# Window attention with the exponential behind the transpose, and mixing rounds written out in a row

## The chip, the core and the metric

The kernel runs on one core of one Trainium2 chip. The metric is the device time of one execution in microseconds, as the median of several. In each kernel's profile, one execution is recorded instruction by instruction; the span is the time from its first to its last instruction.

## What is computed

The input is 32 images of 48 channels, 56x56 tokens, in float32. First comes a convolutional attention block with windows, then on the same tokens a Fourier mixing block and a feed-forward block:

```python
xn = _bn(x, gamma1, beta1)                       # statistics over the whole batch
q, k, v = (_windows(t) for t in jnp.split(_conv1x1(xn, qkv_w, qkv_b), 3, axis=1))
attn = softmax(einsum('bhnqd,bhnkd->bhnqk', q, k) * scale)      # 64 windows of 49 tokens, 4 heads of 12
x = shortcut + _conv1x1(_unwindows(einsum('bhnqk,bhnkd->bhnqd', attn, v)), proj_w, proj_b)
x = x + _conv1x1(gelu(_conv1x1(_bn(x, gamma2, beta2), mlp_w1, mlp_b1)), mlp_w2, mlp_b2)
t = _to_tokens(x)
t = t + fourier_mixer(_ln_t(t))   # fft over tokens, complex gate with relu, inverse fft
t = t + quantised_ffn(_ln_t(t))   # products of values rounded to fp8 e5m2, sums in f16
```

## The kernel before

The kernel has three stages, each a block with its own instruction list for every engine; between engines only semaphores order the work. The order within an engine is written out by hand.

The first stage takes the statistics of x. The second is the attention. It works on 128 groups (`GROUPS`): a group u is one row of eight windows in two images, 392 tokens on each of 2x64 partitions, and `e` is the number of its buffer. Two groups make one turn of a loop on each engine. The parts of a group, with their helpers:

- ScalarE normalises the loaded tokens of group u+2 into windows (`normalise`, L440), reading them with a stride.
- TensorE multiplies them with the weights of q and k (`project_qk`, L520) and v (`project_v`, L529). ScalarE copies the results from PSUM with masks (`evac_q` L453, `evac_k` L458, `evac_v` L466).
- TensorE makes the scores in two halves b (`scores`, L545). VectorE takes each row's maximum (L624) and subtracts it (L627) into the tile probs, 98 partitions (two heads of 49 queries), 16 times 49 keys, each padded with zeros to 64. ScalarE takes the exponential in place (`exps`, L472), one instruction for each half.
- TensorE transposes probs in four parts t (`transposes`, L556), four windows each, into two PSUM banks used in turn; VectorE copies each part to probsT (`evac_probs`, L636). A part may be transposed only when the part two before it has been copied.
- One group later (`attend`) TensorE makes the denominators (L569) and the attention output (L578) from probsT and v. ScalarE inverts the denominators by logarithm and exponential (`invert`, L478, L480), in the same bank as the v product; VectorE multiplies (L643); TensorE projects (`project_out`, L590), VectorE adds the bias (`bias_out`, L649), GpSimd adds the residual (L426) and issues the store (L430). VectorE's bn_stats follows (L657).

The third stage is the mixing, in rounds. `rounds` calls `body(f, m, t)` with three pairs of images at once: f is in the MLP and the first Fourier products, m in the gate and the inverse, t in the feed-forward. Two rounds stand ahead of a loop of fourteen, `with eng.Fori(1, PAIRS - 1)`, and two behind it. In a loop the pair's number is in a register, and the values waited for are worked out by register instructions. A round starts on TensorE with the second Fourier product of m (`dft2`, tile dft), whose result ScalarE scales (L881) and VectorE combines (L1223, L1227). It ends with the first Fourier product of f (`dft1`, tile mixer_in), which ScalarE copies out last (L985), and on VectorE and GpSimd with residual additions (L1280, L833). All matmuls of this stage carry the line of one helper, L1007.

## Time and profile before

| what | value |
|---|---|
| median of 3 runs | 3499.88 us (3499.41 to 3508.11) |
| the profiled execution | 3500.97 us, its span 3499.3 us |
| PE busy in the span | 3005.8 us, 86% |
| DVE busy | 2335.3 us, 67% |
| ACT busy | 2341.3 us, 67% |
| POOL busy | 790.6 us, 23% |
| mean granted TensorE clock | 0.975 |

PE is TensorE's matmul side and PEld its weight loads, DVE is VectorE, ACT ScalarE, POOL GpSimd. The busy shares are means over stages that differ: the tenths of forty slices of the span show VectorE at nine tenths or more in most slices of the attention stage and at four to seven in the mixing, TensorE at eight or nine in both. In a timeline row, "x8" is the number of merged instructions, and the bracket gives the idle time of the engine ahead of them and what ended it. An f32 matmul is recorded as two passes, a transpose as one, so counts are twice those of the source for products. "issue" as a releaser means that the profile shows nothing that the engine waited for.

### The profile page before, as it was taken

How to read it: one execution, taken by the hardware profiler on the slowest of the kernel's cores; microseconds unless marked ns; L12 is line 12 of the kernel's file. 1: busy time of each engine (PE TensorE's matmuls, PEld its weight loads, DVE VectorE, ACT ScalarE, POOL GpSimd, SP SyncE). 2: the span in 40 equal slices, each digit the busy share in tenths (PEclk: the TensorE clock that was granted, in tenths of full speed). 3: DMA queues.
4: the chain of work that ended last, by engine and by line, in shares of the span. 5: the costliest groups of instructions: out<-in, count | busy, mean ns of one | idle time of the engine just before them, and what ended most of it. 6: DMA issues, size and time to landing. Idle time of an engine off the chain costs nothing.

```text
span 3499.3 us, 124535 instructions
## 1 busy us (share of the span) xinstructions
PE 3005.8 (86%) x48232; PEld 2183.9 (62%) x48232; DVE 2335.3 (67%) x4434; ACT 2341.3 (67%) x4433; POOL 790.6 (23%) x837
## 2 busy tenths in 40 slices
PE   0089999999999978998998998998988989989987
PEld 0067777777777736765766756656656657566574
DVE  3479999999899934557457466465474574664666
ACT  0077787887877845667577577576576675775764
POOL 3012222222222230222212212212222222122123
PEclk9999999999999988999999999999999999999997
DMA  6722222222222210010010010010000100100000
GB/s 119 120 53 56 52 57 56 53 57 55 53 57 55 52 31 14 4 29 18 14 29 14 18 29 9 23 29 4 28 24 8 29 16 16 29 13 19 19 6 25
DMA packets 146022, 121.96 MB, mean 35 GB/s; under 512 B 106016, under 2 KB 139808, under 8 KB 144032
## 3 DMA queue, kind: packets, MB, share of 16 engines
q1 hardware_dynamic: 137504, 98.03, 12.8%
q0 software_dynamic: 8192, 19.28, 1.7%
q8 instruction: 241, 3.95, 0.5%
q14 instruction: 85, 0.70, 0.1%
HBM read 78.70 MB, written 38.54 MB: 34 GB/s over the span
## 4 chain that ended last, share of the span: by engine, by line
PE 35%; ACT 13%; issue 8%; DVE 5%; POOL 2%; ACTq 1%; DVEq 0%; DMA 0%; POOLq 0%; SPq 0%
PE bank L1007 35%; ACT var_rstd L866 2%; ACT gate_t L881 2%; POOL two_periods L828 2%; ACT gate_u L890 2%; ACT ffn_y L908 1%; DVE gated L1237 1%; ACT squares L858 1%; DVE tokens_front L1252 1%; ACT mixer_out L900 1%; DVE gate_t L1227 1%; ACT mlp_hidden L852 1%; ACT mlp_in L846 1%; ACT var_rstd L869 1%; DVE ffn_hidden L1263 1%
## 5 line engine op out<-in xcount | busy, mean ns | idle before, releaser
L472 ACT ACTIVATE probs<-probs 98x784 f32<-98x784 f32 x256 | 223.5, 873 | 201.9 <-DVE probs L627 200.5
L1007 PEld LDWEIGHTS bank<-constants,dft 113*96 113x96 f32 x2112 | 229.3, 177 | 167.5 <-issue 120.7
L805 POOL TENSOR_TENSOR out_chunk<-tokens_tail,ffn_o 128x448 f32<-128x448 f32 x112 | 116.8, 1043 | 885.7 <-DVE ffn_o L1268 885.7
L556 PE MATMUL bank<-constants,probs 98*113 98x98 f32 x2048 | 274.8, 277 | 36.8 <-DVE probsT L636 36.2
L1007 PE MATMUL bank<-constants,dft 113*96 113x98 f32 x2112 | 238.8, 263 | 73.9 <-issue 58.1
L1321 DVE COPY dft<-bank 128x462 f32<-128x462 f32 x128 | 82.0, 641 | 317.4 <-PE bank L1007 317.4
L881 ACT ACTIVATE gate_t<-bank,weights 96x245 f32<-96x245 f32 (+1 forms) x448 | 218.1, 540 | 113.2 <-PE bank L1007 112.9
L426 POOL TENSOR_TENSOR x_mid_group<-proj_out,x_residual 128x392 f32<-128x392 f32 x128 | 129.8, 1014 | 705.6 <-DVE proj_out L649 704.0
L636 DVE COPY probsT<-bank 113x392 f32<-113x392 f32 x512 | 263.8, 557 | 35.8 <-PE bank L556 35.8
L624 DVE TENSOR_REDUCE max<-bank 98x16 f32<-98x784 f32 x256 | 248.4, 970 | 46.5 <-PE bank L545 46.5
L556 PEld LDWEIGHTS bank<-constants,probs 98*113 98x113 f32 x2048 | 232.1, 178 | 65.3 <-DVE probsT L636 55.2
L1007 PE MATMUL bank<-mlp_in,weights 64*128 64x448 f32 (+1 forms) x672 | 228.0, 596 | 44.7 <-DVE tokens_front L1252 27.4
L627 DVE TENSOR_TENSOR probs<-bank,max 98x784 f32<-98x784 f32 x256 | 249.9, 976 | 21.5
L1007 PEld LDWEIGHTS bank<-constants,mixer_out 98*33 98x33 f32 x6144 | 202.3, 156 | 91.1 <-DVE idft L1273 44.4
L858 ACT ACTIVATE squares<-bank 128x448 f32<-128x448 f32 x224 | 120.5, 538 | 194.2 <-PE bank L1007 194.2
L545 PE MATMUL bank<-k,q 64*98 64x98 f32 x4096 | 231.8, 256 | 1.5 <-ACT k L458 1.5
L1007 PEld LDWEIGHTS bank<-wa,gated 96*98 96x98 f32 x2112 | 201.3, 173 | 48.1 <-DVE gate_t L1227 41.7
L545 PEld LDWEIGHTS bank<-k,q 64*98 64x98 f32 x4096 | 202.1, 163 | 46.0 <-issue 37.5
L1007 PE MATMUL bank<-constants,mixer_out 98*33 98x49 f32 x6144 | 217.3, 227 | 12.5 <-DVE idft L1273 6.7
L1205 DVE SCALAR_TENSOR_TENSOR two_periods<-bank,constants,var_rstd 128x448 f32<-128x448 f32 x112 | 76.6, 684 | 225.8 <-ACT var_rstd L869 225.8
L1007 PE MATMUL bank<-wa,gated 96*98 96x48 f32 x2112 | 208.8, 255 | 17.8 <-DVE gate_t L1227 16.0
L1007 PE MATMUL bank<-squares,constants 128*128 128x448 f32 x448 | 205.0, 551 | 12.2 <-ACT var_rstd L866 12.1
(127 smaller groups left out, 6876.4 us busy)
## 6 DMA issues: line engine op xcount, KB each, us to landing
x_stats_in<-x_dram SPq DMA_DIRECT2D x32, 588.0 KB, 10.5
x_group<-x_dram SPq DMA_DIRECT2D x256, 73.5 KB, 2.5
x_residual<-x_dram SPq DMA_DIRECT2D x256, 73.5 KB, 1.9
x_mid<-x_mid_group POOLq DMA_DIRECT2D x256, 73.5 KB, 2.1
xmid_chunk<-x_mid SPq DMA_DIRECT2D x224, 84.0 KB, 2.0
out_dram<-out_chunk SPq DMA_DIRECT2D x224, 84.0 KB, 1.9
weights<-weights_dram SPq DMA_DIRECT2D x1, 1121.0 KB, 5.1
constants<-constants_dram SPq DMA_DIRECT2D x1, 471.0 KB, 6.2
```

The source lines that it names most:

```text
L426: nc.gpsimd.tensor_tensor(xm[:, o, :], xt[:, o, :], res[:, e, :], ALU.add)\
L472: nc.scalar.activation(live, live, ACT.Exp, scale=SCALE).then_inc(exs.sem, 1)
L545: ins = nc.tensor.matmul(psum[0:2 * WT, 2 * b + r, n * 2 * WT:(n + 1) * 2 * WT], q[own, e, b, n, :, :].rearrange("p h t -> p (h t)"), k[ow ...
L556: ins = nc.tensor.transpose(T[r][PROW, n * 2 * WT:(n + 1) * 2 * WT], p[0:2 * WT, b, r, n, :, :].rearrange("p s t -> p (s t)")[:, PROW], c( ...
L624: nc.vector.tensor_reduce(top, src, AX.X, ALU.max).then_inc(mxs.sem, 1)
L627: nc.vector.tensor_tensor(p[0:2 * WT, b, :, :, :, 0:WT].rearrange("p r w s t -> p r (w s) t"), src, top.unsqueeze(3).to_broadcast([2 * WT, ...
L636: nc.vector.tensor_copy(pt[PROW, e, r, :, b, :, :].rearrange("p h w t -> p w h t"), T[r][PROW, 0:2 * W4 * WT].rearrange("p (w h t) -> p w ...
L805: nc.gpsimd.tensor_tensor(ob[:, k % 2, :], xb[:, tok], o16[:, k % 2, :], ALU.add)\
L858: nc.scalar.activation(sq[:, n % (LAG + 1), :], bank_of["xc" + ln, n][:, 0:CH], ACT.Square)\
L881: nc.scalar.activation(tr[:, n % TR, j, 0:cnt * N2].rearrange("p (k f) -> p k f", f=N2), xr[:, :, 0, :], ACT.Identity, bias=w(bi, slice(0, ...
L1007: return nc.tensor.matmul(dst, lhs, rhs, start=start, stop=stop)
L1321: nc.vector.tensor_copy(fa[:, :, s:s + cnt], bank_of["a", n][:, 0:cnt * 2 * K1] .rearrange("p (h k) -> p k h", h=cnt)).then_inc(a_s.sem, 1)
```

## The change

In the attention stage the exponential moves behind the transpose. VectorE's shifted scores are transposed as they are (the tile is now called shifted), all 128 columns of them, where 113 were transposed before. ScalarE takes the exponential of each transposed part while it takes it out of PSUM to probsT: four instructions of 113x392 in the place of two of 98x784, and `evac_probs` is gone. The padding rows now hold exp(0) = 1 instead of 0; the rows of v and of the ones that multiply them are zero. The normalisation moves from ScalarE to VectorE. The orders change: TensorE transposes parts 0 and 1 directly behind `attend`, parts 2 and 3 behind `project_v`; ScalarE inverts first, and takes parts 0 and 1 ahead of q and k, parts 2 and 3 between k and v. VectorE's loop has one turn less, its last two groups stand behind it. Semaphores are renamed to match. In the mixing stage the loop of fourteen rounds becomes fourteen rounds written out, on every engine.

```diff
@@ attention, ScalarE @@
-                def normalise(u, e):
-                    act.wait_ge(raw_in[e], 16 * (u - e) + 32)
-                    act.wait_ge(vps.sem, vps.done(u - 2))
-                    nc.scalar.activation(
-                        xg[:, e, :].rearrange("p (ww wi wj) -> p ww wi wj", ww=GW, wi=WS),
-                        raw[:, e, :].rearrange("p (wi wj ww) -> p ww wi wj", wi=WS, ww=GW),
-                        ACT.Identity, bias=bn_bias[0][:, :], scale=bn_scale[0][:, :]).then_inc(xg_s.sem, 1)
...
-                def exps(u, t):
-                    act.wait_ge(sub.sem, sub.done(u, t))
-                    live = p[0:2 * WT, t, :, :, :, 0:WT].rearrange("p r w s t -> p (r w s) t")
-                    nc.scalar.activation(live, live, ACT.Exp, scale=SCALE).then_inc(exs.sem, 1)
+                def exps(u, e, t):
+                    b, r = divmod(t, 2)
+                    act.wait_ge(tps.sem, tps.done(u, t))
+                    if t == 0:
+                        act.wait_ge(ops.sem, ops.done(u - 2))
+                    nc.scalar.activation(pt[PROW, e, r, :, b, :, :].rearrange("p h w t -> p w h t"),
+                                         T[r][PROW, 0:2 * W4 * WT].rearrange("p (w h t) -> p w h t", w=W4, h=2),
+                                         ACT.Exp, scale=SCALE).then_inc(exs.sem, 1)
...
-                def group(u, e, before=True, more=True, far=True):
-                    exps(u, 0)
+                def group(u, e, before=True, more=True):
                     if before:
                         invert(u - 1)
-                    exps(u, 1)
+                    exps(u, e, 0)
+                    exps(u, e, 1)
                     if more:
                         evac_q(u + 1, 1 - e)
                         evac_k(u + 1, 1 - e)
+                    exps(u, e, 2)
+                    exps(u, e, 3)
+                    if more:
                         evac_v(u + 1, 1 - e)
-                    if far:
-                        normalise(u + 2, e)
@@ attention, TensorE @@
                 def transposes(u, t):
                     b, r = divmod(t, 2)
-                    pe.wait_ge(exs.sem, exs.done(u, b))
-                    pe.wait_ge(ptsb.sem, ptsb.done(u, t - 2))
+                    pe.wait_ge(sub.sem, sub.done(u, b))
+                    pe.wait_ge(exs.sem, exs.done(u, t - 2))
                     for n in range(W4):
-                        ins = nc.tensor.transpose(T[r][PROW, n * 2 * WT:(n + 1) * 2 * WT],
-                                                  p[0:2 * WT, b, r, n, :, :].rearrange("p s t -> p (s t)")[:, PROW],
+                        ins = nc.tensor.transpose(T[r][:, n * 2 * WT:(n + 1) * 2 * WT],
+                                                  p[0:2 * WT, b, r, n, :, :].rearrange("p s t -> p (s t)"),
                                                   c("ident")[0:2 * WT, 0:2 * WT])
...
                     if before:
                         attend(u - 1, 1 - e)
+                    transposes(u, 0)
+                    transposes(u, 1)
                     if more:
                         project_qk(u + 1, 1 - e)
                         project_v(u + 1, 1 - e)
-                    for t in range(4):
-                        transposes(u, t)
+                    transposes(u, 2)
+                    transposes(u, 3)
                     if before:
                         project_out(u - 1)
@@ attention, VectorE @@
-                def evac_probs(u, e, t):
...
-                    nc.vector.tensor_copy(pt[PROW, e, r, :, b, :, :].rearrange("p h w t -> p w h t"),
-                                          T[r][PROW, 0:2 * W4 * WT].rearrange("p (w h t) -> p w h t", w=W4, h=2))\
-                        .then_inc(ptsb.sem, 1)
+                def normalise(u, e):
+                    dve.wait_ge(raw_in[e], 16 * (u - e) + 32)
+                    dve.wait_ge(vps.sem, vps.done(u - 2))
+                    nc.vector.tensor_scalar(
+                        xg[:, e, :].rearrange("p (ww wi wj) -> p ww wi wj", ww=GW, wi=WS),
+                        raw[:, e, :].rearrange("p (wi wj ww) -> p ww wi wj", wi=WS, ww=GW),
+                        bn_scale[0][:, :], bn_bias[0][:, :], ALU.mult, ALU.add).then_inc(xg_s.sem, 1)
...
                     if twice:
                         stats(u - 2, e)
-                    for t in range(4):
-                        evac_probs(u, e, t)
+                    if far:
+                        normalise(u + 2, e)
                     if before:
                         bias_out(u - 1, 1 - e)
@@ mixing rounds, all engines @@
                 body(0, None, None)
                 body(1, 0, None)
-                with eng.Fori(1, PAIRS - 1) as i:
+                for i in range(1, PAIRS - 1):
                     body(i + 1, i, i - 1)
                 body(None, PAIRS - 1, PAIRS - 2)
                 body(None, None, PAIRS - 1)
```

TensorE, in the attention loop, from the attention output to the projection out (L578 and L572 is the attention output, L520/L514 q and k, L529/L523 v, L556/L550 the transposes, L590/L584 the projection). Before:

```order
L578 MATMUL bank<-probsT,v 32x49 x32
L513 REGISTER_ALU
L514 REGISTER_ALU
L520 MATMUL bank<-xn_group,weights 64x196 x8
L529 MATMUL bank<-weights,xn_group 49x48 x16
L554 ISA
L556 MATMUL bank<-constants,probs 113x98 x8
L554 REGISTER_ALU
L556 MATMUL bank<-constants,probs 113x98 x4
L554 REGISTER_ALU
L556 MATMUL bank<-constants,probs 113x98 x4
L590 MATMUL bank<-attn_out,weights 64x196 x4
```

Now:

```order
L572 MATMUL bank<-probsT,v 32x49 x32
L547 REGISTER_ALU
L548 ISA
L550 MATMUL bank<-constants,shifted 128x98 x8
L507 REGISTER_ALU
L514 MATMUL bank<-xn_group,weights 64x196 x8
L523 MATMUL bank<-weights,xn_group 49x48 x16
L548 REGISTER_ALU
L550 MATMUL bank<-constants,shifted 128x98 x4
L548 REGISTER_ALU
L550 MATMUL bank<-constants,shifted 128x98 x4
L584 MATMUL bank<-attn_out,weights 64x196 x4
```

The first two parts of the transposes have moved ahead of q, k and v, and take 128 columns.

ScalarE, in the attention loop, from the v evacuation of one group (with the normalisation behind it before) to q and k of the next. Before:

```order
L466 COPY v<-bank 49x32x12 x2
L438 ISA
L439 REGISTER_ALU
L440 ACTIVATE xn_group<-x_group,bn_bias,bn_scale 128x392
L470 ISA
L472 ACTIVATE probs<-probs 98x16x49
L478 ACTIVATE recip<-bank 128x392
L480 ACTIVATE recip<-recip 128x392
L470 REGISTER_ALU
L472 ACTIVATE probs<-probs 98x16x49
L451 REGISTER_ALU
L453 ACTIVATE q<-bank,constants 128x8x49 x2
```

Now:

```order
L457 COPY v<-bank 49x32x12 x2
L471 REGISTER_ALU
L473 ACTIVATE recip<-bank 128x392
L475 ACTIVATE recip<-recip 128x392
L462 ISA
L465 ACTIVATE probsT<-bank 113x4x2x49
L462 REGISTER_ALU
L465 ACTIVATE probsT<-bank 113x4x2x49
L441 ISA
L442 REGISTER_ALU
L444 ACTIVATE q<-bank,constants 128x8x49 x2
L449 ACTIVATE k<-bank,constants 128x8x49 x2
```

Two exponentials stand ahead of v, the inversion comes first, and the exponentials read the bank into probsT.

TensorE at the end of a mixing round in the loop (mixer_in is the first Fourier product, dft the second; ISA and REGISTER_ALU rows work out and carry waits; what stands behind the branch is the round that follows the loop). Before:

```order
L1007 MATMUL bank<-constants,mixer_in 49x66 x14
L1004 REGISTER_ALU
L1007 MATMUL bank<-constants,mixer_in 49x66 x10
L1193 ISA
L759 REGISTER_ALU
L759 COMPARE_AND_BRANCH
L1007 MATMUL bank<-constants,dft 96x98 x5
L1007 MATMUL bank<-tokens_tail,constants 128x448
```

Now, between two rounds that were turns of the loop:

```order
L1006 MATMUL bank<-constants,mixer_in 49x66 x14
L1006 MATMUL bank<-constants,idft 48x64 x14
L1006 MATMUL bank<-constants,mixer_in 49x66 x80
L1006 MATMUL bank<-constants,dft 96x98 x5
L1006 MATMUL bank<-tokens_tail,constants 128x448
L1006 MATMUL bank<-constants,dft 96x98 x5
```

The way back (COMPARE_AND_BRANCH, to the first dft product of the loop) and the register instructions are gone; the next round's products follow directly.

## Rows read from the trace of the kernel before

**Rows 1.** Windows by round: length, busy of five engines, PEclk, DMA

```profile
1438.88:1572.64 133.76, 123.37 (x1606) 86.10 (x1607) 81.69 (x179) 93.73 (x190) 29.38 (x27) 0.99 0.07 20
1572.64:3347.95 1775.31, 1620.66 (x20879) 1131.09 (x20879) 1060.71 (x2327) 1214.42 (x2458) 381.48 (x351) 0.98 0.07 19
```

**Rows 2.** Timeline (start, us, operation, [idle before]): scores, second and last group

```profile
196.53 1.63 PE L545 MATMUL bank<-k,q 64*98 64x98 f32 x32
...
1231.37 1.80 PE L545 MATMUL bank<-k,q 64*98 64x98 f32 x32
```

**Rows 3.** Timeline of one attention period

```profile
705.71 1.80 PE L545 MATMUL bank<-k,q 64*98 64x98 f32 x32
...
706.70 0.98 DVE L624 TENSOR_REDUCE max<-bank 98x16 f32<-98x784 f32 x1 [0.22 <-PE bank L545]
...
707.45 0.87 PE L569 MATMUL bank<-probsT,constants 113*32 113x392 f32 x8
...
709.01 0.90 PE L520 MATMUL bank<-xn_group,weights 64*64 64x196 f32 x16
...
709.60 0.97 DVE L627 TENSOR_TENSOR probs<-bank,max 98x784 f32<-98x784 f32 x1
709.62 0.50 ACT L478 ACTIVATE recip<-bank 128x392 f32<-128x392 f32 x1
...
710.16 0.94 PE L529 MATMUL bank<-weights,xn_group 128*49 128x48 f32 x32 [0.26 <-ACT recip L478]
...
711.03 0.87 PEld L556 LDWEIGHTS bank<-constants,probs 98*113 98x113 f32 x8
711.03 1.03 PE L556 MATMUL bank<-constants,probs 98*113 98x98 f32 x8
...
711.38 1.05 ACT L453 ACTIVATE q<-bank,constants 128x392 f32<-128x392 f32 x2
711.73 1.02 DVE L636 COPY probsT<-bank 113x392 f32<-113x392 f32 x2
...
712.34 1.11 PE L556 MATMUL bank<-constants,probs 98*113 98x98 f32 x8 [0.27 <-DVE probsT L636]
713.01 1.04 DVE L636 COPY probsT<-bank 113x392 f32<-113x392 f32 x2 [0.26 <-PE bank L556]
713.26 0.97 ACT L466 COPY v<-bank 49x384 f32<-49x384 f32 x2
...
713.38 0.56 PE L590 MATMUL bank<-attn_out,weights 64*64 64x196 f32 x8
...
713.87 1.80 PE L545 MATMUL bank<-k,q 64*98 64x98 f32 x32
714.01 0.63 DVE L649 TENSOR_SCALAR proj_out<-bank,weights 128x392 f32<-128x392 f32 x1
```

**Rows 4.** Timeline in a mixing round: loads of 96 columns

```profile
1451.71 0.92 PEld L1007 LDWEIGHTS bank<-constants,dft 113*96 113x96 f32 x10 [1.04 <-issue]
```

**Rows 5.** Groups by line and form (count, busy us, mean ns, idle): attention, then the rounds

```profile
L440 ACT ACTIVATE xn_group<-x_group,bn_bias,bn_scale 128x392 f32<-128x392 f32 x97 | 107.3, 1106 | 2.5
...
L1280 DVE SCALAR_TENSOR_TENSOR tokens_tail<-two_periods,bn_offset_col,tokens_tail 128x448 f32<-128x448 f32 x91 | 112.4, 1303 | 14.7 <-ACT two_periods L980 14.7
```

**Rows 6.** TensorE's waits, thirteen rounds (us, times, longest); two boundaries, timeline

```profile
PE bank L1007 <- issue: 59.3, 21, 4.7
...
1451.72 1.08 PE L1007 MATMUL bank<-constants,dft 113*96 113x98 f32 x10 [0.89 <-ACT dft L985]
...
1455.85 0.46 DVE L1223 SCALAR_TENSOR_TENSOR gate_u<-bank,weights,gate_t 96x245 f32<-96x245 f32 x1
...
1863.46 1.50 PE L1007 MATMUL bank<-constants,dft 113*96 113x98 f32 x10 [4.29 <-issue]
...
1866.11 0.47 DVE L1223 SCALAR_TENSOR_TENSOR gate_u<-bank,weights,gate_t 96x245 f32<-96x245 f32 x1 [1.84 <-ACT gate_t L881]
```

**Rows 7.** DMA queues in thirteen rounds: packets, MB, share

```profile
q8 instruction: 196, 3.21, 0.8%
```

More of the change, by code:

```diff
@@ L226, in build @@
         sub = step("scores_shifted", 2, 2)
-        exs = step("probs_ready", 2, 2)
-        tps = step("probs_transposed", 4, 2)
-        ptsb = step("probsT_ready", 4, 2)
+        tps = step("shifted_transposed", 4, 2)
+        exs = step("probsT_ready", 4, 2)
         ops = step("attn_out_product", 1, 2)
@@ L382, in build @@
             v = sb("v", [128, 2, GW, 2, 2, 32], at=part)
-            p = sb("probs", [128, 2, 2, W4, 2, 64], at=part)
+            p = sb("shifted", [128, 2, 2, W4, 2, 64], at=part)
             mx = sb("max", [128, 2, 2, 2 * W4], at=part)
@@ L489, in group @@
                         evac_k(u + 1, 1 - e)
+                    exps(u, e, 2)
+                    exps(u, e, 3)
+                    if more:
                         evac_v(u + 1, 1 - e)
-                    if far:
-                        normalise(u + 2, e)
                 act.preload_act_table_set("natural_log_exp_and_others")
                 act.wait_ge(s_init2, 5)
-                normalise(0, 0)
-                normalise(1, 1)
                 evac_q(0, 0)
@@ L505, in _ @@
                 group(GROUPS - 3, 1)
-                group(GROUPS - 2, 0, far=False)
-                group(GROUPS - 1, 1, more=False, far=False)
+                group(GROUPS - 2, 0)
+                group(GROUPS - 1, 1, more=False)
                 invert(GROUPS - 1)
@@ L561, in attend @@
                 def attend(u, e, last=False):
-                    pe.wait_ge(ptsb.sem, ptsb.done(u))
+                    pe.wait_ge(exs.sem, exs.done(u))
                     pe.wait_ge(vsb.sem, vsb.done(u if last else u + 1))
@@ L629, in softmax_shift @@
                                             ALU.subtract).then_inc(sub.sem, 1)
-                def evac_probs(u, e, t):
-                    b, r = divmod(t, 2)
-                    dve.wait_ge(tps.sem, tps.done(u, t))
-                    if t == 0:
-                        dve.wait_ge(ops.sem, ops.done(u - 2))
-                    nc.vector.tensor_copy(pt[PROW, e, r, :, b, :, :].rearrange("p h w t -> p w h t"),
-                                          T[r][PROW, 0:2 * W4 * WT].rearrange("p (w h t) -> p w h t", w=W4, h=2))\
-                        .then_inc(ptsb.sem, 1)
+                def normalise(u, e):
[5 more added lines that the diff above has]
+                        bn_scale[0][:, :], bn_bias[0][:, :], ALU.mult, ALU.add).then_inc(xg_s.sem, 1)
                 def normalise_out(u):
@@ L657, in stats, with group @@
                     nc.vector.bn_stats(st2[:, bass.ds(u, 1), :], xm[:, e, :]).then_inc(mstat.sem, 1)
-                def group(u, e, before=True, twice=True):
+                def group(u, e, before=True, twice=True, far=True):
                     softmax_shift(u, 0)
@@ L671, in _ @@
                 dve.wait_ge(s_init2, 5)
+                normalise(0, 0)
+                normalise(1, 1)
                 group(0, 0, before=False, twice=False)
                 group(1, 1, twice=False)
-                with dve.Fori(0, GROUPS // 2 - 1) as j:
+                with dve.Fori(0, GROUPS // 2 - 2) as j:
                     for e in range(2):
                         group(2 * j + 2 + e, e)
+                group(GROUPS - 2, 0, far=False)
+                group(GROUPS - 1, 1, far=False)
                 normalise_out(GROUPS - 1)
```

## The prediction, made before the changed kernel ran

> **What bounds the kernel now.** I read the busy times by stage first, then for each stage one period in order of time, and then how the stages repeat. Two stages count. Attention is 128 groups; from the second to the last the scores start at 196.53 and at 1231.37 [rows 2], so 126 periods of 8.213 us. Most of the rest are the mixing rounds, of which thirteen in the loop alone take 1775.3 us [rows 1].
>
> Inside the period that starts at 705.71 [rows 3] VectorE is the engine that hardly rests: its idle time is 0.22 us ahead of the maxima and 0.26 us ahead of a copy, and its work by these rows is about 7.7 us: two maxima, two shifts, four copies of transposed probabilities, three smaller ones. TensorE follows it twice: 0.27 us for a VectorE copy before the second pair of transposes, 0.26 us for ScalarE's logarithm before the v product. It never waits long: TensorE is the next bound, and close. So what counts is how much TensorE time a period holds once these waits are gone.
>
> A mixing round lasts 1775.31 / 13 = 136.56 us in the loop [rows 1]. At each of the loop's 13 ways back TensorE stands still for 4.3 to 4.7 us "for issue": the row of waits has 59.3 us in 21 of them; two boundaries are shown in [rows 6].
>
> **Part 1, attention.** Off VectorE go four copies (two take 1.02 us, two 1.04 us [rows 3]), on it comes one normalisation of 128x392. Off ScalarE go two exponentials over 98x784 and the normalisation (1.106 us [rows 5]); on it come four exponentials over 113x392 that read PSUM. TensorE has the same products in another order, and transposes 128 columns in place of 113.
>
> TensorE's sum from starts to starts [rows 3]. Both scores 705.71 to 707.45: 1.74. Denominators and attention output to 709.01: 1.56. Every block that is followed without a wait is followed 0.06 to 0.07 us before its modelled end (707.45 against 705.71 + 1.80; 711.03 against 710.16 + 0.94; 713.87 against 713.38 + 0.56). So q and k take 0.90 - 0.07 = 0.83, v 0.87, each pair of transposes 1.03 - 0.07 = 0.96, the projection out 0.49. Together 1.74 + 1.56 + 0.83 + 0.87 + 1.92 + 0.49 = 7.41 us. The wider transposes: eight weight loads of 113 columns start over 0.87 us with some 0.18 for the last, (0.87 - 0.18) / 7 = 0.099 each; ten of 96 columns, (0.92 - 0.18) / 9 = 0.082 each [rows 3, 4]. Both are 0.86 to 0.88 ns for a column, so 15 columns more cost 13 ns, 16 times a period: +0.21 (between 0, if the moving side hides it, and 0.28, in proportion to a whole pair). That makes 7.62; I take 7.60.
>
> Does anyone come later than TensorE? Start s with the scores. The first shift ends at s + 2.97 in [rows 3] (two of the 0.98 operations behind a start at s + 0.99), the transposes start at s + 3.30. The second shift ends at s + 4.86, and the second pair starts at s + 6.0. ScalarE: the logarithm starts when the denominators are there (s + 2.6) instead of behind an exponential, so it is done at 3.1 and the v product at s + 5.2 no longer waits. First transpose done at s + 4.0 (711.03 to the copy at 711.73: 0.70), two exponentials to 5.0; q and k from 5.3 (0.90 behind the product's start at 4.36); by [rows 3] 1.88 from q's start to v's start (711.38, 713.26), between which two exponentials now stand. What these cost is not in the trace. The nearest row is the logarithm, also out of PSUM with 392 elements: 0.50. Other bound: the normalisation's 1.106, the one ScalarE row here with a permuted reading. I take 0.50. Then v ends at 5.3 + 1.88 + 1.0 + 0.97 = s + 9.15, and the next denominators, which need it, can start at 7.60 + 1.74 = s + 9.34: cover 0.19 us. VectorE: second shift 4.86, then attention output 0.57, statistics 0.56, normalisation, and the biased output which waits for the projection at s + 7.7. The normalisation's price on VectorE: from 0.63, the TENSOR_SCALAR of 128x392 of [rows 3], to 1.30, VectorE's dearest row of about that size (128x448, SBUF to SBUF [rows 5]); cover is 7.7 - 6.0 = 1.7, so it costs nothing at either end. It issues no DMA; the transfer that follows it has a period of slack, since it now goes out earlier.
>
> So the period is 7.60 in place of 8.213: 126 x 0.61 = **77 us less**. Bounds: 7.45 (waits between blocks a bit shorter, the columns hidden) and 7.75 (exponentials at 0.6, ScalarE last).
>
> **Part 2, rounds in a row.** Removed: 13 ways back, and register arithmetic ahead of waits. The second I put at nothing: it runs while the engine is busy with the instruction before (ScalarE's and VectorE's neighbours stand equally close in the loop and outside it). For the first the kernel shows its own counterpart: the round before the loop runs straight into it. There TensorE waits 0.89 us, for ScalarE, and goes on at 1451.72; VectorE then comes last, its gate work starts at 1455.85 without idle time, right behind its residual additions. In the loop TensorE waits 4.29 us and VectorE starts its gate work after 1.84 us of idle [rows 6]. So not all of the 4.3 us comes back: VectorE is busy with the residuals. The whole is read from the rounds: the one entered without a jump takes 133.76 us, those entered by one 136.56 [rows 1], 2.80 us, times 13 = **36 us less**. Bounds 2.3 and 3.5 a round: 30 to 45.
>
> The Trainium skill, "Runtime: NRT & Kernel Launch", section "Instruction fetch mechanics", says that a taken branch out of the window breaks the sequential prefetch and stalls for the fetch. By that rule alone the whole stall above 0.89 us would come back, 13 x 3.5 = 46 us, and the time would be ten lower than mine; that it is fetched again is in this trace: 196 packets of code for TensorE in thirteen rounds [rows 7]. It also means that a straight program fetches no more than the loop does.
>
> **The sum.** The profiled execution took 3500.97 us (span 3499.3, 1.7 around it), 1.1 above the median of 3499.88. 3501 - 77 - 36 = **3388 us**. With the bounds of both parts: 3501 - 96 - 45 = 3360 to 3501 - 58 - 30 = 3413.
>
> **Rivals.**
> (a) ScalarE becomes attention's last engine, or TensorE keeps small waits between the moved blocks: four exponentials at 0.65, or 0.3 us more in all. Against it: cover of 0.19 and 0.50 for the logarithm. For it: every term there is packed within 0.2 us. Period 7.9: 3501 - 39 - 36 = 3426 us.
> (b) The rounds give nothing: VectorE's residuals and GpSimd's behind them are late anyway, or straight code stalls as often elsewhere. For it: VectorE has only 1.84 us idle at the boundary. Against it: the round at 133.76. 3501 - 77 = 3424 us.
> (c) Slower: the exponentials, with their permuted writing, cost what the normalisation costs, 1.1 us. First two from s + 4.0 to 6.2, q and k only then, v at 6.2 + 1.88 + 2.2, its end at s + 11.25. The period is 11.25 - 1.74 = 9.5: 3501 + 126 x 1.3 - 36 = 3629 us. It decides from a period of 8.50 on, where the 36 us are used up. Against it: the copies of q and k write in the same runs of 49 and take 0.53 each [rows 3].
> (d) Neither part does what it says, 3501 us.
>
> **Chances.** Forecast 0.68, (a) 0.14, (b) 0.10, (c) 0.04, (d) 0.04. A measurement of this kernel tells 0.3% (10 us) from no change. Faster: the forecast, (a) and (b), 0.92; same, most of (d), 0.03; slower 0.05. The range takes the forecast's own and reaches to (a) and (b): 3350 to 3428.
>
> **What would show it.** A period of the scores of 7.6; TensorE's waits before the v product and the second transposes gone; transposes 0.112 apart; ScalarE's four exponentials at 0.50 to 0.55 and v's evacuation ending just ahead of the denominators; VectorE idle for over a microsecond before the biased output. In the rounds: TensorE under 1 us idle at a boundary, then 2.3 us for VectorE, and rounds of about 133.8. Wrong if the exponentials take over 0.65, if TensorE's clock is not at its full level in attention, or if the rounds stay at 136.6.

## The result, and the profile of the changed kernel

The changed kernel takes 3317.45 us (median of 4 runs, 3313.06 to 3319.43) against 3501.45 for the kernel before (4 runs): a ratio of 0.947 with the interval 0.9453 to 0.9486. It is faster, as forecast, but by 184 us where 113 were forecast, and it lies 33 us under the range. The profiled execution took 3318.35 us with a span of 3316.6; the granted clock is 0.978, against 0.975 before, so the clock is not what changed.

The stages first. The scores give attention; the copies of the inverse Fourier result into two_periods (ScalarE, seven in each of sixteen rounds) give the rounds, by their first and last start. In the changed kernel, timeline and then the view of one line (count, ns min/median/max, first and last start):

```profile
190.82 1.63 PE L539 MATMUL bank<-k,q 64*98 64x98 f32 x32
...
1085.83 1.66 PE L539 MATMUL bank<-k,q 64*98 64x98 f32 x32
```

```profile
L979 ACT COPY two_periods<-bank x112: 950/956/1004, 1293.0 to 3269.5; 128x448 f32<-128x448 f32 x112
```

In the kernel before, the same copies:

```profile
L980 ACT COPY two_periods<-bank x112: 950/954/1004, 1437.9 to 3452.4; 128x448 f32<-128x448 f32 x112
```

| stretch of the span | before, us | after, us | difference |
|---|---|---|---|
| start to the scores of the second group | 196.5 | 190.8 | -5.7 |
| second to last scores, 126 periods | 1034.8 (8.213 each) | 895.0 (7.103 each) | -139.8 |
| last scores to the first of these copies | 206.5 | 207.2 | +0.6 |
| first to last of these copies, fifteen rounds | 2014.5 | 1976.5 | -38.0 |
| to the end | 46.9 | 47.1 | +0.2 |

The scores of before are [rows 2]. The first line is mostly the statistics stage, which this change doesn't touch: with the same attention code the second scores came at 190.8 us in the changed kernel and at 188.3, 194.9 and 199.4 in three of the kernels below (a_out128, attn_only and a_pairs). So a difference of up to 11 us between two single executions says nothing, and the experiments are read by stage.

One period of the changed attention (start, duration, engine, operation, and in brackets the idle time ahead and what ended it), which answers to [rows 3]:

```profile
652.46 1.72 PE L539 MATMUL bank<-k,q 64*98 64x98 f32 x32
...
652.98 0.97 ACT L457 COPY v<-bank 49x384 f32<-49x384 f32 x2
...
654.12 0.87 PE L563 MATMUL bank<-probsT,constants 113*32 113x392 f32 x8
...
655.05 0.50 ACT L473 ACTIVATE recip<-bank 128x392 f32<-128x392 f32 x1 [1.09 <-PE bank L563]
...
655.67 0.89 PE L550 MATMUL bank<-constants,shifted 98*128 98x98 f32 x8
...
656.26 0.89 ACT L465 ACTIVATE probsT<-bank 113x392 f32<-113x392 f32 x2
...
656.49 0.90 PE L514 MATMUL bank<-xn_group,weights 64*64 64x196 f32 x16
...
657.31 0.94 PE L523 MATMUL bank<-weights,xn_group 128*49 128x48 f32 x32
...
658.18 0.89 PE L550 MATMUL bank<-constants,shifted 98*128 98x98 f32 x8
...
658.38 0.63 DVE L630 TENSOR_SCALAR xn_group<-x_group,bn_scale,bn_bias 128x392 f32<-128x392 f32 x1
...
659.00 0.56 PE L584 MATMUL bank<-attn_out,weights 64*64 64x196 f32 x8
...
659.57 0.47 PE L539 MATMUL bank<-k,q 64*98 64x98 f32 x5
659.63 0.63 DVE L644 TENSOR_SCALAR proj_out<-bank,weights 128x392 f32<-128x392 f32 x1 [0.63 <-PE bank L584]
```

No PE row has a bracket: TensorE waits for nobody and its blocks fill the period. The exponentials cost what was forecast (0.89 for two; 510 ns mean over all 512), v's copy ends at 653.95, 0.17 us ahead of the denominators, VectorE is idle ahead of the biased output. What is shorter than forecast are the transposes: from 655.67 to 656.49 and from 658.18 to 659.00, 0.82 us a pair, with 128 columns, against 0.96 before with 113.

A boundary of two rounds, which answers to [rows 6], and TensorE's waits over the whole span (total, times, longest):

```profile
1440.57 1.06 PE L1006 MATMUL bank<-constants,dft 113*96 113x98 f32 x10 [0.64 <-issue]
...
1443.48 1.55 DVE L1279 SCALAR_TENSOR_TENSOR tokens_tail<-two_periods,bn_offset_col,tokens_tail 128x448 f32<-128x448 f32 x1
...
1444.95 0.46 DVE L1222 SCALAR_TENSOR_TENSOR gate_u<-bank,weights,gate_t 96x245 f32<-96x245 f32 x1
...
1446.60 1.95 PE L1006 MATMUL bank<-constants,dft 113*96 113x98 f32 x10 [2.56 <-DVE gate_t L1226]
```

```profile
PE bank L1006 <- DVE gate_t L1226: 62.3, 50, 2.6
...
PE bank L1006 <- issue: 10.6, 17, 0.6
```

In the kernel before:

```profile
PE bank L1007 <- issue: 60.2, 23, 4.7
...
PE bank L1007 <- DVE gate_t L1227: 30.8, 40, 2.5
```

The stall of 4.3 to 4.7 us "for issue" is gone: 0.64 is left. VectorE's gate work follows its residual additions with no idle time, and TensorE waits 2.56 us for it: that part of the stall came back as a wait, as forecast. Over the whole span these two waits together fell by only 49.6 - 31.5 = 18.1 us, while the rounds fell by 38.0. The rest is in the work itself. The fifteen rounds before, then after (length, then busy time and count of PE; the third number from the end is the granted clock):

```profile
1437.90:3452.40 2014.50, 1831.75 (x23810) 1289.59 (x23810) 1213.97 (x2667) 1371.08 (x2778) 437.75 (x400) 0.97 0.07 19
```

```profile
1293.00:3269.50 1976.50, 1812.14 (x23810) 1275.87 (x23810) 1218.23 (x2667) 1374.93 (x2779) 436.09 (x400) 0.98 0.07 19
```

TensorE was idle 18.4 us less and busy 19.6 us less, with the same 23810 matmul records. The granted clock was lower before (0.97 against 0.98). Behind a stall the products show it: ten records of dft take 1.50 us behind 4.29 us of standing still [rows 6], 1.06 us here behind 0.64. It falls behind the wait of 2.56 us as well: from 1446.60 to 1450.00 it is 0.50, the lower of its two levels. So about half of what the way back costs is longer work and not standing still. That the clock makes up all of the 19.6 us is argued, not tested.

The queues of code:

```profile
q8 instruction: 213, 3.49, 0.4%
q14 instruction: 75, 0.61, 0.1%
```

Rounds written in a row fetch no more code than the loop: 213 packets on q8 in the whole kernel, against 241 in the kernel before.

### The profile page after: what moved, and what is told of

The parts are those of the page before. It is cut to its first block, busy times and chain, and to the rows that moved or that the text cites. A ratio compares the mean times of both kernels' runs of the same rounds, so it can differ in the third digit from the quotient of the medians.

```text
span 3316.6 us, 118416 instructions
## 1 busy us (share of the span) xinstructions
PE 2918.0 (88%) x48232; PEld 2114.2 (64%) x48232; DVE 2150.2 (65%) x4050; ACT 2211.1 (67%) x4561; POOL 789.0 (24%) x837
## 4 chain that ended last, share of the span: by engine, by line
PE 34%; ACT 13%; DVE 12%; issue 4%; POOL 3%; DMA 0%; DVEq 0%; ACTq 0%; POOLq 0%; SPq 0%
PE bank L1006 34%; DVE tokens_tail L1279 4%; ACT gate_t L880 3%; ACT var_rstd L865 2%; POOL two_periods L827 2%; ACT gate_u L889 1%; DVE gate_t L1226 1%; DVE gate_u L1222 1%; DVE ffn_hidden L1262 1%; ACT ffn_y L907 1%; DVE ffn_y L1258 1%; ACT two_periods L979 1%; DVE gated L1236 1%; ACT squares L857 1%; ACT mlp_in L845 1%
## 5 line engine op out<-in xcount | busy, mean ns | idle before, releaser
L623 DVE TENSOR_TENSOR shifted<-bank,max 98x784 f32<-98x784 f32 x256 | 249.9, 976 | 32.8
L465 ACT ACTIVATE probsT<-bank 113x392 f32<-113x392 f32 x512 | 229.8, 510 | 17.4 <-PE bank L550 5.3
L550 PE MATMUL bank<-constants,shifted 98*128 98x98 f32 x2048 | 228.7, 255 | 1.6 <-DVE shifted L623 1.6
L539 PE MATMUL bank<-k,q 64*98 64x98 f32 x4096 | 221.7, 255 | 2.0 <-ACT k L449 0.8
L851 ACT ACTIVATE mlp_hidden<-bank 128x448 f32<-128x448 f32 x336 | 168.1, 555 | 68.5 <-PE bank L1006 68.3
L1006 PE MATMUL bank<-mlp_hidden,weights 128*64 128x448 f32 (+1 forms) x672 | 205.0, 560 | 0.0
```

The costliest lines, as they stand in the source:

```text
L465: nc.scalar.activation(pt[PROW, e, r, :, b, :, :].rearrange("p h w t -> p w h t"), T[r][PROW, 0:2 * W4 * WT].rearrange("p (w h t) -> p w h ...
L539: ins = nc.tensor.matmul(psum[0:2 * WT, 2 * b + r, n * 2 * WT:(n + 1) * 2 * WT], q[own, e, b, n, :, :].rearrange("p h t -> p (h t)"), k[ow ...
L550: ins = nc.tensor.transpose(T[r][:, n * 2 * WT:(n + 1) * 2 * WT], p[0:2 * WT, b, r, n, :, :].rearrange("p s t -> p (s t)"), c("ident")[0:2 ...
L623: nc.vector.tensor_tensor(p[0:2 * WT, b, :, :, :, 0:WT].rearrange("p r w s t -> p r (w s) t"), src, top.unsqueeze(3).to_broadcast([2 * WT, ...
L851: nc.scalar.activation(hid[:, k % 2, j, :], bank_of["up", HB * k + j][:, 0:CH], ACT.Gelu)\
L1006: return nc.tensor.matmul(dst, lhs, rhs, start=start, stop=stop)
```

## The experiments

All were timed beside the kernel before. The period of attention is the start of the last scores less that of the second group's, by 126; the rounds are the first to the last start of the copies into two_periods.

| kernel | median, us | ratio to before, interval | period | rounds |
|---|---|---|---|---|
| changed | 3317.45 | 0.947, 0.9453 to 0.9486 | 7.103 | 1976.5 |
| a113 | 3343.19 | 0.9562, 0.9539 to 0.9585 | 7.357 | 1975.5 |
| a_widths | 3324.64 | 0.9506, 0.9485 to 0.9527 | 7.174 | 1976.7 |
| a_even | 3314.50 | 0.9473, 0.9453 to 0.9492 | 7.101 | 1975.2 |
| b128 | 3490.93 | 0.9973, 0.9964 to 0.9983 | 8.141 | 2010.7 |
| order_old | 3440.42 | 0.9831, 0.9811 to 0.9851 | 8.082 | 1971.3 |
| norm_act | 3316.86 | 0.9481, 0.9465 to 0.9498 | 7.114 | 1980.5 |
| attn_only | 3354.15 | 0.9585, 0.9561 to 0.9609 | 7.104 | 2012.2 |
| rounds_only | 3457.44 | 0.9886, 0.9862 to 0.9910 | 8.212 | 1976.5 |
| a_pairs | 3333.92 | 0.9518, 0.9498 to 0.9538 | 7.107 | 1991.7 |
| a_out128 | 3339.72 | 0.9540, 0.9521 to 0.9559 | 7.106 | 1992.5 |
| a_hole | 3284.12 | 0.9378, 0.9363 to 0.9394 | 7.106 | 1948.7 |

Seven of these kernels have the mixing code of the changed one (changed, a113, a_widths, a_even, order_old, norm_act, rounds_only). Their rounds lie between 1971.3 and 1980.5 us, with a mean of 1976.0; TensorE's busy time in them is lowest and highest in the same two kernels, 1803.7 in order_old and 1814.2 in norm_act. The three with the loop as it was (the kernel before with 2014.5, b128, attn_only) have a mean of 2012.5 and busy times of 1828.6 to 1831.8. So a difference between two kernels in the last column is good to some 5 us, while periods of the same attention code agree within 0.005.

**Were the transposes quick because they were wider? (a113)**

```diff
-                        ins = nc.tensor.transpose(T[r][:, n * 2 * WT:(n + 1) * 2 * WT],
-                                                  p[0:2 * WT, b, r, n, :, :].rearrange("p s t -> p (s t)"),
+                        ins = nc.tensor.transpose(T[r][PROW, n * 2 * WT:(n + 1) * 2 * WT],
+                                                  p[0:2 * WT, b, r, n, :, :].rearrange("p s t -> p (s t)")[:, PROW],
```

> The changed kernel with its transposes narrowed back to 113 columns. Theory (a load of all 128 columns starts the next one sooner than a load of 113): each of 16 transposes takes about 99 ns from start to start instead of 84, a pair of parts 0.96 instead of 0.82 us, the period of the scores goes from 7.10 to 7.38, and the time from 3317 to about 3352 us. Rival (the transposes were quick because of the new order, or because ScalarE no longer works in the same tile): the pairs stay at 0.82, the time within 3 us of 3317. Rival (my forecast, cost by the column): 0.87 ns less for a column, the pairs at 0.72, period 6.9, 3292 us.

The period went to 7.357, 32 us over 126 periods, and the median 26 us up. A pair of parts is at 0.96 again. In the timeline of a113 the pair and what follows it, then its group of weight loads (count, busy, mean ns):

```profile
651.94 1.03 PE L550 MATMUL bank<-constants,shifted 98*113 98x98 f32 x8
...
652.90 0.89 PE L514 MATMUL bank<-xn_group,weights 64*64 64x196 f32 x16
```

```profile
L550 PEld LDWEIGHTS bank<-constants,shifted 98*113 98x113 f32 x288 | 31.2, 178 | 2.2
```

The same group in the changed kernel:

```profile
L550 PEld LDWEIGHTS bank<-constants,shifted 98*128 98x128 f32 x296 | 26.1, 141 | 2.7
```

A load of 128 columns takes 141 ns, one of 113 takes 178. The width is the cause; order and the place of the exponential are not, and for these two widths a cost by the column has the wrong sign.

**From which width on? (a_widths, a_even)** The four parts get a width each, `wid = (116, 120, 124, 127)[t]`, then `(114, 118, 122, 126)[t]`, in the same two lines.

> The changed kernel with the four transposed parts made 116, 120, 124 and 127 columns wide. If only the full 128 is quick and the rest goes by the column (0.87 ns each from start to start): 101, 104, 108 and 110 ns for a transpose of the four parts, against 84 with 128, period 7.10 + 4 x (17 + 20 + 24 + 26 ns) = 7.45, 3361 us. If quickness sets in at some width below 127, the parts above it stay at 84 ns and the time lies between. If width has nothing to do with it, 3317 us.

> The changed kernel with the four transposed parts 114, 118, 122 and 126 columns wide: even, but no multiple of four. In the run before, parts of 116, 120 and 124 were quick and one of 127 was not. If even widths suffice: 84 ns from start to start everywhere (the 98 moving columns), weight loads near 135 ns each, period 7.10, about 3317 us. If it takes a multiple of four: 0.86 ns a column, 98 to 108 ns, loads of 178 to 190 ns, period 7.10 + 4 x (14 + 17 + 21 + 24 ns) = 7.40, about 3355 us.

The loads of a_widths, then, in a fence of its own, those of a_even:

```profile
L551 PEld LDWEIGHTS bank<-constants,shifted 98*127 98x127 f32 x76 | 9.9, 190 | 0.0
L551 PEld LDWEIGHTS bank<-constants,shifted 98*120 98x120 f32 x72 | 7.0, 138 | 0.0
L551 PEld LDWEIGHTS bank<-constants,shifted 98*124 98x124 f32 x72 | 6.6, 139 | 1.0
L551 PEld LDWEIGHTS bank<-constants,shifted 98*116 98x116 f32 x72 | 6.5, 135 | 1.2
```

```profile
L551 PEld LDWEIGHTS bank<-constants,shifted 98*126 98x126 f32 x72 | 7.1, 140 | 0.0
L551 PEld LDWEIGHTS bank<-constants,shifted 98*118 98x118 f32 x72 | 7.0, 136 | 0.0
L551 PEld LDWEIGHTS bank<-constants,shifted 98*122 98x122 f32 x72 | 6.6, 139 | 1.0
L551 PEld LDWEIGHTS bank<-constants,shifted 98*114 98x114 f32 x72 | 6.4, 134 | 1.7
```

My theory for a_widths, that only the full 128 is quick, fell: only 127 was slow, and the period rose by 0.07 instead of 0.35. The second set tells even from multiple of four: even is enough. From 114 to 128 columns the duration goes from 134 to 141 ns, 0.5 ns for a column; between the two odd widths, 113 and 127, from 178 to 190, 0.86 ns for a column. So with an even width a column costs a little over half. One column more than before, 114, already loads in 134 ns, and with 114 to 126 columns the period is 7.101, the same as with 128; all four parts at 114 were not run.

**Does the width matter for a product as well? (a_out128)** The rows of gated get padding, and each load takes 30 columns more:

```diff
-                        ins = mm(bank_of["t", n][0:2 * N2, r * C:(r + 1) * C],
-                                 g[:, (NX * b + tile) % GR, row, :, :].rearrange("p r f -> p (r f)"), wa2[0:MH, :])
+                        at = GP * ((NX * b + tile) % GR) + 2 * N2 * row
+                        ins = mm(bank_of["t", n][:, r * C:(r + 1) * C], g_all[:, at:at + 128], wa2[0:MH, :])
```

> The changed kernel with the mixer_out products of the rounds (66 a round, each two passes, stationary gated of 96 x 98) loading 128 columns, the added ones being padding whose results nobody reads. It tells whether width matters for a product as it does for a transpose. If f32 products load by the column, 0.86 ns each whatever the width (98 columns are even and take 85 to 87 ns from start to start): 112 ns instead of 86, 132 x 26 ns = 3.4 us a round, 3317 + 55 = 3372 us at most. If 128 is quick for products too: 59 ns, 3.6 us less a round, about 3270 us.

In the changed kernel twenty of these loads, then in a_out128:

```profile
1326.88 1.81 PEld L1006 LDWEIGHTS bank<-wa,gated 96*98 96x98 f32 x20 [0.96 <-DVE gate_t L1226]
```

```profile
1320.52 2.31 PEld L1009 LDWEIGHTS bank<-wa,gated 96*128 96x128 f32 x20 [0.83 <-DVE gate_t L1229]
```

By the mean durations in the two kernels, 171 and 196 ns, the loads start (1.81 - 0.17) / 19 = 86 ns apart with 98 columns and (2.31 - 0.20) / 19 = 111 ns with 128: 0.87 ns a column, though both widths are even. Nor do the other f32 products of 128 columns in the changed kernel, which load in 184 to 212 ns in one round, for instance:

```profile
L1006 PEld LDWEIGHTS bank<-squares,constants 128*128 128x128 f32 x28 | 4.8, 190 | 4.6 <-issue 2.9 <-ACT squares L857 1.5
```

A product doesn't load quickly at any of these widths; a transpose of even width does. The transposes of odd width, 178 ns with 113 columns and 190 with 127, are close to the products (171 with 98, 196 with 128). Of the 50 us more that the loads take (132 x 25 ns in each of fifteen rounds), 16 us reached the rounds (1992.5 against 1976.5). The rest lay beside other waits: TensorE is not what sets all of a round.

The Trainium skill, "TensorE: Matmul & The Clock Gate", section "LDWEIGHTS (loading the stationary operand)", puts a load at its columns divided by 1.2, in ns. By that rule 98 columns take 82 ns and 128 take 107, near the 86 and 111 here; for the transposes it would make 128 columns dearer than 113, as I had it, and there the measured 141 against 178 ns decides otherwise.

**Wider transposes in the kernel before (b128)**, the diff of a113 the other way round.

> The kernel before with all 128 columns transposed, nothing else changed. By the theory of the width a pair of parts takes 0.82 us of TensorE instead of 0.96 here too (loads of 141 ns instead of 178). But VectorE comes last in this attention, so most of it turns into waits for VectorE: period 8.1 to 8.2 instead of 8.21, 3485 to 3501 us. Rival (transposes were quick only because the exponential in place was gone): loads stay at 178 ns.

Loads of 141 ns here too, so it was not the new place of the exponential. The period fell by 0.07 (8.213 to 8.141), the time by 0.27% (interval 0.17 to 0.36). The rest became waiting. TensorE's waits in b128:

```profile
PE bank L556 <- DVE probsT L636: 53.9, 127, 1.9
```

In the kernel before this wait was 36.2 us in 128 times. The same edit is worth 9 us under a VectorE bound and 32 us (a113 against the changed kernel) once TensorE is the bound.

**What is the order worth? (order_old)**

```diff
-                    transposes(u, 0)
-                    transposes(u, 1)
                     if more:
                         project_qk(u + 1, 1 - e)
                         project_v(u + 1, 1 - e)
-                    transposes(u, 2)
-                    transposes(u, 3)
+                    for t in range(4):
+                        transposes(u, t)
```

ScalarE's order is changed with it: inverse, q, k, parts 0 and 1, v, parts 2 and 3. So this run prices the two orders together.

> The changed kernel with TensorE's order as it was (all four transposed parts behind the v product), and ScalarE's order to suit: inverse, q, k, parts 0 and 1, v, parts 2 and 3. If the gain is the work taken off VectorE alone, the period stays near 7.1 to 7.3 and the time under 3345 us. If the new order is what hides ScalarE's four instructions, the third part waits for the first exponential, behind q and k: first transposes at 4.9 us behind the scores, exponentials of parts 0 and 1 from 6.3 to 7.3, projection out at 7.7, period 8.25 to 8.4, 3317 + 126 x 1.15 to 1.3 = 3462 to 3481 us.

Period 8.082: nearly all of attention's gain is lost, though VectorE has as little work as in the changed kernel. In the timeline of order_old the third part waits for the first exponential, which stands behind q and k:

```profile
656.09 0.89 PE L550 MATMUL bank<-constants,shifted 98*128 98x98 f32 x8
656.30 1.07 ACT L449 ACTIVATE k<-bank,constants 128x392 f32<-128x392 f32 x2
...
657.24 0.91 ACT L465 ACTIVATE probsT<-bank 113x392 f32<-113x392 f32 x2
657.81 0.95 PE L550 MATMUL bank<-constants,shifted 98*128 98x98 f32 x8 [0.83 <-ACT probsT L465]
```

The mechanism is the expected one, its price 0.17 us a period lower than the least I had; hence the median below my 3462.

**What is the move of the normalisation worth? (norm_act)** `normalise(u + 2, e)` goes back from VectorE's group to the end of ScalarE's, with the two calls ahead of the loops.

> The changed kernel with the normalisation back on ScalarE, behind v's evacuation. ScalarE's work in a period is then 0.50 + 0.53 (inverse) + 4 x 0.45 (exponentials by pairs of 0.90) + 1.07 + 1.07 + 0.97 + 1.09 = 7.05 us in a period of 7.10, and the logarithm starts 0.9 us later than now. If ScalarE becomes the last engine: period 7.2 to 7.5, 3330 to 3367 us. If the move of the normalisation was worth nothing, 3317 us; if ScalarE's order with it lets TensorE wait at several places, 7.6 or more, over 3380 us.

Nothing: period 7.114. My case that ScalarE becomes the last engine fell. In the timeline of norm_act:

```profile
652.32 1.17 ACT L439 ACTIVATE xn_group<-x_group,bn_bias,bn_scale 128x392 f32<-128x392 f32 x1
...
653.51 0.50 ACT L481 ACTIVATE recip<-bank 128x392 f32<-128x392 f32 x1
```

The normalisation fits into the 1.09 us that ScalarE otherwise waits ahead of the logarithm; I had delayed the logarithm by 0.9 us, and had not counted that wait as room.

**The rounds (attn_only, rounds_only, a_pairs).** attn_only is the changed kernel with `with eng.Fori(1, PAIRS - 1) as i:` back, rounds_only the kernel before without it. a_pairs has seven turns of two rounds:

```diff
-                for i in range(1, PAIRS - 1):
-                    body(i + 1, i, i - 1)
+                with eng.Fori(0, PAIRS // 2 - 1) as j:
+                    for e in range(2):
+                        body(2 * j + 2 + e, 2 * j + 1 + e, 2 * j + e)
```

> The changed kernel with the loop over the mixing rounds put back: attention changed alone. If the parts add up: rounds of 136.5 us instead of 133.9, 3317 + 35 = 3352 us, attention's period 7.10 as in the changed kernel. Rival (part of the gain in the rounds comes from the attention part, or the reverse, for example by the place of the code in memory): more than 5 us away from 3352.

> The kernel before with the fourteen mixing rounds written in a row, attention as before. If the parts add up: attention's period stays 8.21, rounds take 133.8 instead of 136.6, 3501 - 36 = 3465 us. Rival (the rounds give less on their own): more than 5 us above that.

> The changed kernel with the fourteen rounds in a loop of seven turns, two rounds in each turn. If each way back costs its 2.7 us: six of them, 3317 + 16 = 3333 us. Rival (it is not the way back but the register arithmetic, or the whole loop): as with the loop of single rounds, about 3352 us. Rival (only some ways back stall): near 3317 us.

TensorE's waits for issue in attn_only, then in a_pairs:

```profile
PE bank L1006 <- issue: 60.4, 18, 4.8
```

```profile
PE bank L1007 <- issue: 28.4, 9, 4.7
```

The parts add up. The loop costs 38.0 us under the old attention (2014.5 against 1976.5) and 35.7 under the new one (2012.2 against 1976.5); the period of attention is 8.21 and 7.10 with either form of the rounds. Between the means of all kernels with the loop and all with the rounds in a row it is 36 us. rounds_only came out 8 us better than expected in the median and attn_only 2 us worse; by stage the first gained 38 instead of 36, and the rest of its profiled span is the start (second scores at 185.8). With six ways back instead of thirteen, a_pairs pays 15.2 us (1991.7 against 1976.5), 2.5 for each, or 1.9 to 3.4 against the lowest and highest rounds of the same code without a loop; thirteen cost 2.7 to 2.9 each. So the cost goes with the number of ways back, and the register arithmetic, which a_pairs keeps, costs nothing that shows.

**A version that beats both (a_hole).** The zeroing of two_periods stands on the way from the mixer's first product to the inverse's copies: GpSimd may zero it only when TensorE has read it, and ScalarE must wait. It is split between GpSimd and VectorE, which idles there:

```diff
-                        nc.gpsimd.memset(ring[:, :], 0.0).then_inc(hole_s.sem, 1)
+                        nc.gpsimd.memset(ring[:, 0:HOLE], 0.0).then_inc(hole_s.sem, 1)
@@ VectorE, ahead of its copies of dft1 @@
+                        nc.vector.memset(ring[:, HOLE:], 0.0).then_inc(hole2_s.sem, 1)
```

> The changed kernel with the zeroing of two_periods in each round split: GpSimd zeroes columns 0 to 3720, VectorE (idle there for 13 us) the other 2552. In the changed kernel GpSimd's memset takes 5.33 us, ScalarE waits 4.90 us for it and TensorE 1.72 us, and the copies that follow lead to the residual additions on VectorE, which come last at the boundary of the rounds. If this chain sets the round: the copies start about 2 us earlier, 15 rounds at 1.7 to 2.0 us less, 3317 - 26 to 30 = about 3290 us. Rival (TensorE takes over with the first Fourier products that stand between): under 1 us a round, 3302 us or more. Slower if VectorE's part takes over 3 us and holds up its copies of dft1: above 3317 us.

In the changed kernel, timeline:

```profile
1421.62 5.33 POOL L827 MEMSET two_periods<- 128x6272 f32 x1 [15.97 <-PE bank L1006]
...
1426.98 1.75 ACT L979 COPY two_periods<-bank 128x448 f32<-128x448 f32 x2 [4.90 <-POOL two_periods L827]
```

In a_hole:

```profile
1417.02 3.20 POOL L829 MEMSET two_periods<- 128x3720 f32 x1 [15.97 <-PE bank L1009]
1417.56 2.19 DVE L1326 MEMSET two_periods<- 128x2552 f32 x1 [11.27 <-PE bank L1009]
...
1420.25 1.77 ACT L982 COPY two_periods<-bank 128x448 f32<-128x448 f32 x2 [2.77 <-POOL two_periods L829]
```

The wait fell from 4.90 to 2.77 us, 2.13 less, and the rounds from 1976.5 to 1948.7: 27.8 us, 1.85 a round. Against the lowest and the highest rounds of the same code without this edit it is 1.5 to 2.1 a round. So this chain, and not TensorE, sets most or all of the round at that place. The median is 3284.12 us, 6.2% below the kernel before; its interval doesn't touch that of the changed kernel.

## Why the prediction was wrong in its size

Point by point.

1. *What bounds attention.* Right: VectorE was last, TensorE next, and with its waits gone TensorE's sum is the period. The starts of the changed period sum to 7.11, and 7.103 is the mean. The prediction left out a third idle stretch of VectorE, 0.20 us ahead of the attention output in the period that it reads; its sum doesn't use it.
2. *TensorE's sum of 7.41 without the wider transposes.* Right to 0.05: a113, which has 113 columns, measured 7.357.
3. *"The wider transposes ... 15 columns more cost 13 ns, 16 times a period: +0.21 (between 0 ... and 0.28)."* **This is the step that failed.** Its measured value is 7.103 - 7.357 = -0.25. The difference of 0.46 us, 126 times, is 58 of the 63 us by which attention's gain of 140 exceeded the forecast 77; the other 5 are step 2 and my rounding of 7.62 to 7.60. The slope of 0.86 to 0.88 ns for a column was a true reading of two widths, 96 and 113, and a_out128 bears it out for products up to 128. But the row of 96 columns was a product's and that of 113 a transpose's of odd width. I took them for one law and drew it on to an even transpose, which no row showed, and bounded the term below at 0, without a reason that excluded a gain. An honest bound for a form that the trace doesn't show would have reached below nothing. A period of 7.1 gives 3501 - 140 - 36 = 3325 us, and 3316 with the upper bound of the rounds.
4. *The exponentials at 0.50 us each, normalisation hidden on VectorE, v's cover of 0.19.* The first two were right: 0.51, and 0.63 with TensorE never waiting for it. VectorE's idle time ahead of the biased output is 0.63 and not "over a microsecond", since the period is shorter. The cover came out at 0.17, but by two errors that cancel. v's copy ends 1.49 us behind the next scores (653.95 against 652.46), that is 7.10 + 1.49 = 8.59 behind its own, where 9.15 was forecast. The denominators start 1.66 behind the next scores, at 8.76. Had the 9.15 been true, v would have held up a period of 7.1. norm_act adds that the move of the normalisation was not needed for the gain.
5. *The rounds, -36.* Right in size: 38.0 measured, 36 between the means. The waits are those stated: TensorE idle 0.64 us at the boundary, then 2.56 us for VectorE. But they make up only about half, idle time 18.4 us less; the other 19.6 us are busy time, for which the prediction named no cause. It came out because the 2.80 us were read from whole rounds, which held both: in its own rows PE is busy 123.37 us in the round entered without a jump, and 1620.66 / 13 = 124.67 in the others. The Trainium skill, "Runtime: NRT & Kernel Launch", section "Instruction fetch mechanics", has a taken branch out of the window stall for the fetch, and by that rule alone the whole stall, by the prediction's working 46 us, would have come back. The stall and its going are in the traces (60.2 us of waits for issue before, 10.6 after), but 31.5 us of it turned into waits for VectorE's gate work (30.8 to 62.3). The profile names the queue of the 196 packets, q8, and not the engine; that it is TensorE's was taken for granted.
6. *The rivals.* (a), ScalarE last or small waits, is refuted: no TensorE wait in the period, and 1.17 us more on ScalarE cost nothing. (b), nothing from the rounds, is refuted by rounds_only. (c), exponentials at 1.1, and (d) didn't occur. None of them looked to the side on which the time fell.
7. *The start* took 5.7 us less; the statistics stage moves by as much between executions of the same code, so it is no part of the change as far as these runs show.

What stays open: why an odd width loads slowly in a transpose, and whether it holds for types other than f32, for fewer than 113 columns or for other than 98 rows; none of these was run. No run has the new order with the exponential still ahead of the transposes, so how much of attention's gain needs the exponential's move is not shown; order_old shows only that in TensorE's old order all the rest of the change together is worth 0.13 us a period (8.213 to 8.082). That the quick transposes now go at the pace of their 98 moving columns (0.82 us for eight, much as for the products with 98 moving columns) is argued from the rows, not tested.

## What to carry to other kernels

A cost for each column, row or byte holds for the form it was read from; before it is drawn on to another width, ask whether operation, parity and alignment are the same, and if not, let the bound go below nothing. For f32 transposes on TensorE near the full width (113 to 128 columns were measured), give the stationary side an even number of columns, with a column of padding if need be. An edit on the engine that comes second is worth little alone and its full size once the first engine is relieved, so price it at the bound that the whole change leaves; and where a fill stands between two engines, look for an idle one to share it.

## What the runs showed of the hardware

- Loads of f32 for a transpose: 134 to 141 ns with 114 to 128 columns where the number is even, 178 and 190 ns with 113 and 127.
- Loads of f32 for a product: 0.87 ns for a column from start to start, 86 ns with 98 columns and 111 with 128, both even; a single one lasts 171 and 196 ns.
- A way back of the mixing loop stalls TensorE for up to 4.8 us and costs the round 2.5 to 2.9, about half of it in busy time of TensorE (1831.75 against 1812.14 us in fifteen rounds, the granted clock 0.97 against 0.98); the kernel with fourteen rounds in a row moved 213 packets of code on q8, the one with the loop 241.
- A memset of f32 takes 0.85 ns for an element of a partition on GpSimd (5.33 us for 6272) and 0.86 on VectorE (2.19 us for 2552). GpSimd kept 0.86 (3.20 us for 3720) with VectorE at it in the same tile.
